# New tick tables for the side work of a 16-head attention stage

**Profiler page.** One profiled execution on the slowest core, in us unless ns is written; L12 is line 12 of the kernel. 1 busy time (PEld: TensorE's weight loads), 2 busy tenths in 40 slices (PEclk: granted clock), 3 DMA queues, 4 the chain that ended last, 5 costly groups with the idle time before them and its releaser, 6 DMA issues. The chain is left out here.

```text
span 5127.0 us, 65161 instructions
## 1 busy us (share of the span) xinstructions
PE 4101.3 (80%) x23438; PEld 2832.8 (55%) x23438; DVE 2496.6 (49%) x4367; ACT 1998.0 (39%) x3621; POOL 2022.4 (39%) x2049
## 2 busy tenths in 40 slices
PE   5698779658999970993688876967988888799995
PEld 2576367435666650992344444535666667655663
DVE  5432561224444448224456552227889888511222
ACT  3212412232332320222455551227888888212222
POOL 4424032221222220664112211117999889441223
PEclk9767887779999985996899998988999999799998
DMA  4631161110000024995344321010121111632224
GB/s 124 201 118 31 34 208 38 55 69 10 9 17 9 9 68 146 264 297 148 102 119 124 91 77 60 29 47 28 44 64 52 48 46 48 193 107 68 46 46 122
DMA packets 311729, 438.12 MB, mean 85 GB/s; under 512 B 68870, under 2 KB 225862, under 8 KB 307286
## 3 DMA queue, kind: packets, MB, share of 16 engines
q1 hardware_dynamic: 288902, 403.60, 25.7%
q0 software_dynamic: 22512, 30.36, 3.2%
HBM read 303.84 MB, written 130.03 MB: 85 GB/s over the span
## 5 line engine op out<-in xcount | busy, mean ns | idle before, releaser
L3136 POOL TENSOR_TENSOR mamba_hC<-mamba_h_t,mamba_cb 128x512 f32<-128x512 f32 x512 | 671.4, 1338 | 81.9 <-DVE mamba_h_t L2689 80.0
L2689 DVE TENSOR_TENSOR_SCAN mamba_h_t<-mamba_dA,mamba_pB 128x512 f32<-128x512 f32 x512 | 596.5, 1206 | 118.8 <-PE mamba_pB L3028 54.9
L3028 PE MATMUL mamba_pB<-ident,mamba_dBT 128*128 128x128 f32 x2048 | 326.4, 283 | 57.8 <-DVE mamba_h_t L2689 51.9
L2845 ACT ACTIVATE mamba_dA<-mamba_delta,mamba_a_neg 128x512 f32<-128x512 f32 x512 | 358.1, 716 | 13.1 <-DVE mamba_h_t L2689 12.3
L3028 PEld LDWEIGHTS mamba_pB<-ident,mamba_dBT 128*128 128x128 f32 x2048 | 239.2, 144 | 193.6 <-issue 106.4
L3037 PE MATMUL mamba_pY<-ident,mamba_hC 128*128 128x128 f32 x2048 | 319.7, 280 | 17.7 <-POOL mamba_hC L3136 15.6
L1667 POOL TENSOR_SCALAR mqa_prob<-mqa_prob,mqa_rinv 128x128 f32<-128x128 f32 (+3 forms) x256 | 137.6, 538 | 484.4 <-DVE mqa_rinv L1464 483.8
L2034 DVE TENSOR_REDUCE mha_nmax<-mha_pM 128x1 f32<-128x384 f32 (+3 forms) x352 | 217.2, 639 | 223.8 <-PE mha_pM L2316 221.2
L1525 ACT ACTIVATE mqa_prob<-mqa_pS,mqa_nmax 128x128 f32<-128x128 f32 (+3 forms) x256 | 134.9, 527 | 458.7 <-DVE mqa_nmax L1458 458.7
L2153 ACT ACTIVATE mha_prob<-mha_pW 128x512 f32<-128x512 f32 (+1 forms) x352 | 191.0, 562 | 231.4 <-PE mha_pW L2334 229.6
L1458 DVE TENSOR_REDUCE mqa_nmax<-mqa_pS 128x1 f32<-128x128 f32 (+3 forms) x256 | 124.8, 488 | 315.5 <-PE mqa_pS L1605 312.8
(11 more groups left out here) (564 smaller groups left out, 9448.4 us busy)
## 6 DMA issues: line engine op xcount, KB each, us to landing
expert_w<-in_L_ffn_W SPq DMA_DIRECT2D x48, 1024.0 KB
delta_shared<-delta_w SPq DMA_DIRECT2D x64, 576.0 KB, 4.6
mamba_cb<-mamba_c SPq DMA_DIRECT2D x128, 256.0 KB, 3.1
mha_qkT<-mha_parts_d SPq DMA_DIRECT2D x96, 256.0 KB
delta_w<-delta_wst SPq DMA_DIRECT2D x32, 576.0 KB, 2.8
expert_w<-in_L_ffn_W SPq DMA_DIRECT2D x48, 256.0 KB
top_w<-in_L_ffn_w SPq DMA_DIRECT2D x24, 512.0 KB
top_slots<-top_y SPq DMA_DIRECT2D x1, 9159.0 KB, 43.1
```

The lines of the kernel that those rows point to most:

```text
L2689: nc.vector.tensor_tensor_scan(h_t[:, n % RH, :], dA[:, n % RA, :], pB[n % 2][:, :], 0.0, ALU.mult, ALU.add).then_inc(z["scan_ready"], 1)
L2845: nc.scalar.activation(dA[:, n % RA, :], delta[:, a % 2, ct, :], ACT.Exp, scale=a_neg[:, ct, s:s + 1])\
L3028: last = nc.tensor.transpose(pB[n % 2][:, tok(t)], dBT[:, r % RS, t, ct * P:(ct + 1) * P], c.ident[:, :])
L3136: nc.gpsimd.tensor_tensor(hC[:, n % RO, :], h_t[:, n % RH, :], cb[:, r % RC, :], ALU.mult)\
```

**Starting point.**

- time, median of three: 5104.31 us
- time of the profiled execution: 5128.7 us
- its span: 5127.0 us
- granted TensorE clock, mean: 0.887
- PE busy, whole program: 4101.3 us (80%)
- DVE, ACT, POOL busy: 2496.6, 1998.0, 2022.4 us
- maximum scores of the stage (L2316): from 2467.6 to 3040.0 us

**Computes.**

```python
q, k, v = silu(x @ Wq.T), silu(x @ Wk.T), silu(x @ Wv.T)      # each split in 16 heads of 16
r_q, r_k = norm(q, axis=-1), norm(k, axis=-1)
scores = (q / (r_q + eps)) @ (k / (r_k + eps)).T * (r_q * q_scale) * (r_k.T * k_scale)
scores = where(causal, scores, -inf)
out = softmax(scores) @ v
return out.reshape(B, N, D) @ Wo.T
# around it: x = x + layernorm(attention(layernorm(x)))
```

**Modification.** The shared constants are replaced by one table for each engine, with a tick for every single piece. No piece, tile, ring or semaphore is added or removed; the order of an engine's pieces among each other and against the score units is new. Modulo 44, the output projection of TensorE moves from ticks 31, 32, 34, 35 to 40, 40, 4, 4; VectorE's four subtractions for the lowest part move from 40 to 43 to ticks 1, 4, 5, 8, and those for the rest stay at about 38 to 41 (39, 40, 41, 41); its statistics of the output move from 36, 37 to 0, 5.

```diff
-    X_LOAD, STATS, RSTD, SCALE = -110, -98, -96, -88
-    TURNED, PROJ, SILU, V_PROJ, SQUARES = -86, -82, -74, -72, -73
-    SS, SS_OUT, FACTOR, FACTOR_OUT, SCALED = -66, -63, -59, -58, -53
-    HIGH, REST, MID, LOW = -51, -50, -49, -48
-    H_OUT, M_OUT, L_OUT, H_IN, M_IN, L_IN = -47, -45, -44, -43, -42, -41
-    SUMS_OUT, RINV, RINV_OUT, DIVIDE = S + 16, S + 20, S + 21, S + 25
-    XR_LOAD, Y, Y_STATS, Y_SCALE, Y_NORM, Y_ADD, Y_OUT = S + 29, S + 31, S + 36, S + 38, S + 45, S + 47, S + 48
-    TICKS = range(X_LOAD, (NB - 1) * S + Y_OUT + 1)
+    PE_AT = dict(turn=(-87, -85), proj=(-82, -81, -78, -74), v=(-71, -70), ss=(-63, -63), y=(84, 84, 92, 92))
+    ACT_AT = dict(turn=(-87, -83), proj=(-81, -80, -77, -74), silu=-72, v=(-70, -68), ss=-63, high=(-51, -50, -49, -49), mid=(-50, -48, -47, -46), y=(88, 92), norm=(95, 97))
+    DVE_AT = dict(stats=(-100, -98), scale=(-90, -89), factor=-59, rest=(-49, -48, -47, -47), low=(-43, -40, -39, -36), rinv=59, out=(88, 93))
+    POOL_AT = dict(rstd=-90, square=(-85, -85, -83, -78), scaled=(-62, -62, -53, -51), divide=(57, 59, 59, 69), scale=90, sum=95)
+    SP_AT = dict(x=-108, ss=-70, factor=-55, high=-49, high_in=-48, mid=-49, mid_in=-37, low=-44, low_in=-36, sums=40, rinv=53, xr=71, y=116)
+    FIRST_SLOT, LAST_SLOT = SP_AT["x"], SP_AT["y"]
+    TICKS = range(FIRST_SLOT, (NB - 1) * S + LAST_SLOT + 1)
...
-                        if due(t, REST + i):
-                            rest((t - REST - i) // S, i)
-                        if due(t, LOW + i):
-                            lowest((t - LOW - i) // S, i)
+                        if due(t, DVE_AT["rest"][i]):
+                            rest((t - DVE_AT["rest"][i]) // S, i)
+                        if due(t, DVE_AT["low"][i]):
+                            lowest((t - DVE_AT["low"][i]) // S, i)
...
-                        if due(t, Y + i + i // 2):
-                            out_tile((t - Y - i - i // 2) // S, i)
+                        if due(t, PE_AT["y"][i]):
+                            out_tile((t - PE_AT["y"][i]) // S, i)
```

More of the change, by code:

```diff
@@ L1744, in stage_silu_mha @@
     for t in TICKS:
[L1745 to L1756, removed]
+        for kind, slots in (("x", PE_AT["turn"]), ("qk", PE_AT["proj"])):
+            for i, at in enumerate(slots):
+                if due(t, at):
+                    uses[kind, (t - at) // S, i] = len(uses)
+        for i in range(2):
+            if due(t, PE_AT["v"][i]):
+                uses["v", (t - PE_AT["v"][i]) // S, i] = len(uses)
+            if i == 0 and due(t, PE_AT["ss"][0]):
+                uses["ss", (t - PE_AT["ss"][0]) // S, 0] = len(uses)
+        for i in range(2):
+            if due(t, PE_AT["y"][2 * i]):
+                uses["y", (t - PE_AT["y"][2 * i]) // S, i] = len(uses)
     free_count = {}
@@ L1930, in _ @@
                 for t in TICKS:
[L1931 to L1938, removed]
+                    if due(t, SP_AT["x"]) and t > SP_AT["x"]:
+                        load_x((t - SP_AT["x"]) // S)
@@ L1939, in _ @@
+                    if due(t, SP_AT["ss"]):
+                        lengths((t - SP_AT["ss"]) // S)
+                    if due(t, SP_AT["factor"]):
+                        factors((t - SP_AT["factor"]) // S)
+                    if due(t, SP_AT["high"]):
+                        b = (t - SP_AT["high"]) // S
                         store_part(b, 0, high, high_ready, QT * (b + 1), h_st)
[L1940 to L1943, removed]
+                    if due(t, SP_AT["high_in"]):
+                        load_slots((t - SP_AT["high_in"]) // S, 0, h_st)
@@ L1944, in _ @@
+                    if due(t, SP_AT["mid"]):
+                        b = (t - SP_AT["mid"]) // S
                         store_part(b, 1, mid, mid_ready, QT * (b + 1), m_st)
[L1945 to L1948, removed]
+                    if due(t, SP_AT["mid_in"]):
+                        load_slots((t - SP_AT["mid_in"]) // S, 1, m_st)
+                    if due(t, SP_AT["low"]):
+                        b = (t - SP_AT["low"]) // S
@@ L1949, in _ @@
                         store_part(b, 2, low, low_ready, QT * (b + 1), l_st)
[L1950 to L1957, removed]
+                    if due(t, SP_AT["low_in"]):
+                        load_slots((t - SP_AT["low_in"]) // S, 2, l_st)
@@ L1958, in _ @@
+                    if due(t, SP_AT["sums"]):
+                        sums((t - SP_AT["sums"]) // S)
+                    if due(t, SP_AT["rinv"]):
+                        inverses((t - SP_AT["rinv"]) // S)
+                    if due(t, SP_AT["xr"]):
+                        b = (t - SP_AT["xr"]) // S
                         if b:
@@ L1960, in _ @@
                         sp.dma_start(xr[:, :, :], rows(src)[b]).then_inc(xr_in, 16)
-                    if due(t, Y_OUT):
-                        b = (t - Y_OUT) // S
+                    if due(t, SP_AT["y"]):
+                        b = (t - SP_AT["y"]) // S
                         sp.wait_ge(y_out, b + 1)
@@ L2077, in _ @@
                     for i in range(2):
[L2078 to L2084, removed]
+                        if due(t, DVE_AT["stats"][i]):
+                            stats((t - DVE_AT["stats"][i]) // S, i)
+                        if due(t, DVE_AT["scale"][i]):
+                            scale((t - DVE_AT["scale"][i]) // S, i)
+                        if due(t, DVE_AT["out"][i]):
+                            y_stats((t - DVE_AT["out"][i]) // S, i)
+                    if t == POOL_AT["square"][0]:
                         place_selectors()
-                    if due(t, FACTOR):
-                        factor((t - FACTOR) // S)
+                    if due(t, DVE_AT["factor"]):
+                        factor((t - DVE_AT["factor"]) // S)
                     for i in range(QT):
-                        if due(t, REST + i):
-                            rest((t - REST - i) // S, i)
-                        if due(t, LOW + i):
-                            lowest((t - LOW - i) // S, i)
-                    if due(t, RINV):
-                        inverse((t - RINV) // S)
+                        if due(t, DVE_AT["rest"][i]):
+                            rest((t - DVE_AT["rest"][i]) // S, i)
+                        if due(t, DVE_AT["low"][i]):
+                            lowest((t - DVE_AT["low"][i]) // S, i)
+                    if due(t, DVE_AT["rinv"]):
+                        inverse((t - DVE_AT["rinv"]) // S)
             @block.scalar
@@ L2193, in _ @@
                     for k in range(KD):
-                        if due(t, TURNED + k + 1):
-                            turned_rows((t - TURNED) // S, k)
+                        if due(t, ACT_AT["turn"][k]):
+                            turned_rows((t - ACT_AT["turn"][k]) // S, k)
                     for i in range(QT):
[L2197 to L2200, removed]
+                        if due(t, ACT_AT["proj"][i]):
+                            raw((t - ACT_AT["proj"][i]) // S, i)
+                    if due(t, ACT_AT["silu"], NB + 1):
+                        b = (t - ACT_AT["silu"]) // S
                         if b < NB:
@@ L2206, in _ @@
                     for i in range(2):
[L2207 to L2210, removed]
+                        if due(t, ACT_AT["v"][i]):
+                            raw_v((t - ACT_AT["v"][i]) // S, i)
+                    if due(t, ACT_AT["ss"]):
+                        lengths((t - ACT_AT["ss"]) // S)
                     for i in range(QT):
[L2212 to L2215, removed]
+                        if due(t, ACT_AT["high"][i]):
+                            highest((t - ACT_AT["high"][i]) // S, i)
+                        if due(t, ACT_AT["mid"][i]):
+                            middle((t - ACT_AT["mid"][i]) // S, i)
                     for i in range(2):
[L2217 to L2220, removed]
+                        if due(t, ACT_AT["y"][i]):
+                            raw_y((t - ACT_AT["y"][i]) // S, i)
+                        if due(t, ACT_AT["norm"][i]):
+                            y_norm((t - ACT_AT["norm"][i]) // S, i)
             @block.tensor
@@ L2366, in _ @@
                     for k in range(KD):
-                        if due(t, TURNED + k):
-                            turn_rows((t - TURNED) // S, k)
+                        if due(t, PE_AT["turn"][k]):
+                            turn_rows((t - PE_AT["turn"][k]) // S, k)
                     for i in range(QT):
-                        if due(t, PROJ + 2 * i):
-                            project((t - PROJ - 2 * i) // S, i)
+                        if due(t, PE_AT["proj"][i]):
+                            project((t - PE_AT["proj"][i]) // S, i)
                     for i in range(2):
[L2373 to L2376, removed]
+                        if due(t, PE_AT["v"][i]):
+                            project_v((t - PE_AT["v"][i]) // S, i)
+                        if due(t, PE_AT["ss"][i]):
```

(21 more changed lines are left out.)

**After the run.** The kernel now needs 1.5% less time.

The kernel after takes 5028.71 us, the median of four runs (5024.56 to 5037.26), against 5107.58 us (5101.53 to 5113.79) for the kernel before beside them. The ratio is 0.9848, with a 95% interval from 0.9829 to 0.9866: 78.9 us or 1.5% faster, over three times the 24 us that were forecast, and outside the range.

A forecast was written before the change was run, and what follows sets the result against it. TensorE was taken to bound the attention loop. Per batch 2.5 us of idle time and 1.2 of clock, 3.7 for seven batches, gave 26 us, less 2 for new waits: 24 net, so 5080 us, range 5048 to 5110.

The forecast's parts named there:

- the first term of the sum: In the attention loop's crowded ticks, of 3.3 us TensorE loses in the first 5 us window, some 2.5 return per batch.
- TensorE loses some 80 us in the loop: In the attention loop of 575 us, TensorE loses about 9.8 us of each 70, some 80 us.
- most of its waits are for VectorE: In the loop, TensorE mostly waits for VectorE to free a maximum-score bank or copy the turned maxima.
- The moves on which the prediction rested: Four lowest parts, 2.7 us, go five to nine ticks later; half the output projection, some 4 us, enters crowded ticks.
- The forecast that the output projection fills VectorE's burst: In the crowded ticks, some 4 us of output projection per half batch gives TensorE work that needs no VectorE.
- The clock: In the second 5 us window, at granted clock 0.50, about 1.2 of 2.5 us lost returns in each batch.
- The tail: After the loop, the tail keeps its chains, with a few us either way.
- The feared side: Early engine waits starve the ring of three banks: 4 us more in each of eight batches, 5136 us; slower 0.16.
- A wait that the prediction named: ScalarE's first projection copy stands a tick before the last lowest part it needs; with later factors, some 2 us lost.

**Why the prediction was wrong.**

The change gained 78.9 us where 24 were forecast. In the traces the stage got 76.0 us shorter: TensorE's idle time in the loop gave 41.9 us, its busy time 18.7, the filling 3.3 and the tail 12.1. The main cause is that TensorE no longer stands idle for ScalarE's exponentials: these waits fell from 35.0 us to 1.2 us in the loop, 33.8 of the 41.9 us of idle time. The waits for VectorE gave 5.4 us and those for GpSimd 2.5.

The step that failed is the first term of the sum: it took the idle time that could be won to be waits for VectorE, 2.5 us in each of seven batches, 17.5 us in all, and had no term for the waits for ScalarE, which it put at nothing without a reason. That TensorE loses some 80 us in the loop was right (91.6 measured), and so was that most of its waits are for VectorE: by the rows of the matmuls 53.1 us before, against 35.0 for ScalarE. But the waits for VectorE fell only to 47.7 us, and those for ScalarE to 1.2. What it cites for the waits are rows of the weight loads alone, 77.4 and 26.6 us for VectorE, where the waits for ScalarE's exponentials are 13.1 us and not 35.0. The two rows for VectorE add up to 104.0 us, more than the 91.6 us for which TensorE is idle at all, so that weight loads also wait while matmuls are busy; and after the change they stand at 79.6 and 32.6 us although the loop is 60.6 us shorter.

What ScalarE did: once in each batch it loads the table of the square root, works 0.59 us, and loads that of the exponential, and six times TensorE stood for 3.30 us behind this. Taking the square root out of the kernel before shortened the loop by 20.3 us; moving only TensorE's square sums to the same tick as the root, and the root by one tick, shortened it by 23.3 us; putting the ticks of the square sums, the root and its transfers back in the kernel after made the loop 15.2 us longer and brought the six waits of 3.30 us back; and in the kernel after, taking the root out gives 0.3 us. The loads of tables were not removed but covered, by the 3.62 us of square sums that don't need ScalarE. The Trainium skill, "ScalarE: Activation LUTs", section "What ACT_TABLE_LOAD costs", gives about 1283 ns for a load, and the traces agree, with 1283 ns for each; the drain of about 1380 ns that it adds for each switch is not seen here, where the next instruction starts within 0.02 us of the load's end. A second such wait, seven times 1.2 us and in all 8.5 us, behind the silu and its table's exchange, went with the new ticks of everything from the load of x to the projections of v: with these put back alone it returned to the tenth.

These waits were not won by their own pieces alone. With only the square sums, the root and everything ahead of them at new ticks, the waits for ScalarE fell from 35.0 us to 9.0, but those for VectorE rose by 12.5 and the loop got 19.2 us shorter. With those of the square sums, the root and its transfers alone put back in the kernel after, the waits for VectorE stand at 35.3 us, so the other new ticks do take them down. Each kind of wait takes up part of what the other gives, and the whole gain came only when all parts moved.

The moves on which the prediction rested had the right sign. They were given 24 us in the loop. Alone in the kernel before, with GpSimd's scaling left in its place, the new ticks of the three-part split and of the output projection with all behind it shortened the loop by 10.4 us and the tail by 13.2, and took the waits for VectorE down by 7.3 us, while those for ScalarE rose by 6.5. In the finished kernel putting the split back costs 24.2 us, and the four lowest parts alone 10.2. The forecast that the output projection fills VectorE's burst is not borne out: with it put back, TensorE waited less for VectorE (40.3 us against 47.7) and 27.9 us for the divided rows.

The clock: the prediction gave 1.2 us a batch, 8 us. TensorE's busy time fell by 18.7 us for the same matmuls, at a mean granted clock of 0.93 before and 0.96 after; between its two levels, 1.2 and 2.4 GHz, that is 14% and 8% of the loop at the lower one (twice what is missing to 1), some 80 and 41 us. Half of the difference, an estimate of 20 us, is what the lower level costs, near the 18.7 measured. The prediction saw one stretch at 0.50, behind 5 us in which TensorE had worked 1.68 us and waited for VectorE. It did not see those behind the stalls for ScalarE: in the 4 us behind a stall of 3.30 us the mean clock was 0.50 to 0.62 in five cases of six, after 1.00 ahead of it. The Trainium skill, "TensorE: Matmul & The Clock Gate", in "Part 1: The HAM clock gate (the "warmup" mystery)", says that how busy TensorE has been sets its clock, at one of two levels; these rows agree.

The tail was put at a few us either way and fell by 12.1 us (67.6 to 55.5). It was 67 to 68 us in every run in which both the output projection and the division stood at their old ticks, 54 to 57 in those with the output projection's new ticks, and 58.9 with the division's new ticks alone. That the two output tiles at the end of the loop now follow the last scores instead of standing among them is argued, not tested by itself.

The feared side, that engines stand in waits for pieces of later ticks, is real but did not come about in the full table. In five mixtures of old and new ticks TensorE waited 27.9 to 108.9 us for the divided rows. With only the ticks of the square sums, the root and the transfers around them new, the loop was 34.3 us longer than before, since SyncE stood in a wait ahead of the inverses' transfer; with the ticks of the sums, their inverse and the division put back alone it was 63.0 us longer than after, since GpSimd stood in a wait for the factors ahead of the divisions. A wait that the prediction named, of ScalarE's projection copy for the last lowest part, is there too, 17.7 us in six times, but it is ScalarE's: TensorE's waits for ScalarE are 1.2 us in all. The clashes between new and old ticks are also why the gains don't add: the five parts put back singly cost 15.2, 36.3, 34.2, 24.2 and 63.0 us, 172.9 in all, where the whole loop gained 60.6. How much each part contributes to the 60.6 us can't be said in a single number, and stays open.

**What to carry to other kernels.**

To find out whom TensorE waits for, add up the waits of its matmuls, by releaser, check the sum against its idle time (90.6 of 91.6 us here), and leave the rows of weight loads aside: they also wait while matmuls run. Look then for the short and regular waits (six times 3.3 us) beside the long ones, and for what the releaser did just then; the two table loads cost nothing more once TensorE had a piece of that length that needs neither them nor the function between them. Taking one kind of wait away can lengthen another, so count the waits for every engine after each move. In a kernel of in-order engines with one long list each, a table of ticks is one object: a piece that waits for a late input must not stand ahead of one that a busy engine needs, and a part of a good table can be worse than none of it.

**What the hardware showed that was not expected.**

A stall of 3.3 us costs more than 3.3 us: behind five of six such stalls the mean granted clock of the next 4 us was 0.50 to 0.62, after 1.00 ahead of them, and in the loop 18.7 us of busy time went together with 41.9 us of idle time. The sixth stall of the same length, up to 2693.09 us, was followed by a clock of 1.00, so that its length alone doesn't decide. Two table loads with a square root between them follow each other without a gap, 3.2 us from the first load to the next exponential. And VectorE's cast of the 16 maxima took 1.08 us at 2729.46 us of the kernel before and 0.18 at 2690.33, so a mean of that group says little; why is open.
